# POOL loads its own token rows, and the first stack of queries and keys comes unit by unit (a transformer block on one Trainium2 core)

## The chip, the cores and the metric

The kernel runs on one core of a Trainium2 chip. Five engines work side by side: PE (TensorE: matmul, with its weight load shown as PEld), DVE (VectorE), ACT (ScalarE), POOL (GpSimd) and SP (SyncE, which here only waits and issues transfers). Each works through its own instructions in program order and waits on semaphores. The metric is the device time of one execution in microseconds (us).

## The reference

A LayerNorm over 2,048 tokens of width 256 feeds two branches, and the block adds both to the input: `x + A(xn) + F(xn)`.

- A, called the token part here, is attention between the 16 heads of one and the same token: `q`, `k`, `v` are three projections, for every token the 16 x 16 products of its heads, a causal mask, a softmax over heads, and the weighted sum of `v`.
- F is a transformer block: RMS norm, q/k/v with bias and rotary position, causal attention over the 2,048 tokens in 16 heads of 16, output projection, a second RMS norm, then a mixture of 8 experts of width 176 (the best two of each token) and a shared expert of width 704 with a sigmoid gate.

```python
xn = _layernorm(x)
x = x + _L0_attn_ref(xn, Wq, Wk, Wv) + _L0_ffn_ref(xn, ...)
# _L0_attn_ref, per token:
A = einsum('blhd,blgd->blhg', q, k); A = where(causal, A, -inf)
out = einsum('blhg,blgd->blhd', softmax(A), v)
```

## The kernel before, in words

The order of every engine's work is written out by hand, and semaphores join the engines. There are four stretches.

**Projections (to about 90 us).** 16 tiles of 128 tokens are normalised, turned and projected on PE. For each tile POOL and DVE rotate queries and keys (`rt1`, `roped`), PE turns them (`turn_q`), and ACT and DVE split them into a high and a low half (`sth`, `stl`). SP writes the halves to DRAM (`qk_out`, into `sq`) and reads them back as a stack: `qs[0]` and `ks[0]` hold, for the first group of four heads, high and low halves on different partitions, put there by 12 transfers (`stack_part`, L703). `ka_out` and `aq_out` store the token part's rows into `sa`. The stack of the first 1,024 columns (`FIRST_COLS`, two units of 512) is loaded during the last tiles; PE's first maximum piece waits for it on `stk_first`.

**Ahead work (to about 140 us).** `AHEAD_WORK` mixes the last two turns of queries, the values' projection and the first 79 maximum pieces.

**The attention loop (to about 680 us).** A unit is one group of four heads and one chunk of 512 queries (16 units); a step is one block of 128 keys of one unit, 160 steps. In each step PE computes scores (`st`, L1933), ACT takes the exponential (`pt`, L1247, two per step), and PE weighs the values (`o`, L1952). Between these PE computes the scores once more for later units (the maximum pieces, `mx`, L1838), DVE takes their maxima (L1453), and SP writes the negated maxima of each unit back into the stack (`neg_out`, L717), for which the unit's first scores wait.

Two more jobs run beside the loop, one turn of each every 8.5 steps (`token_step`):

- The token part, 16 tiles: SP loads a tile's rows (`load_a`, L767, into one of two buffers `ain`), POOL multiplies them (`products`, L985), DVE sums them (`alog`, L1494), POOL masks (`amask`, L992), DVE takes maxima (`amx`, L1499), POOL subtracts (`ashift`, L996), ACT takes the exponential (`aexp`, L1280, eight steps after `token_step`), POOL multiplies by the values and adds in a tree (`avp`, L1004 and L1022) and adds the result into `res` (L1036, signalled by `a_done`). The products of tile t + 1 are computed within tile t.
- The split of 17 slices of the expert weights, called weight stages: SP loads a stage (`mraw`, L832, one step after `token_step`; it waits on `w_out` until the store of two stages before has landed), ACT copies the high half (`hi_of_stage`, L1232, six steps after), POOL subtracts for the low half at the end of its token tile (`lo_of_stage`, L1043), and SP stores both halves (`wsp`, L837, sixteen steps after).

SP's loop over steps sends, for each step: negated rows, context stores, stack parts of the next group, then stage loads, stage stores, shared weights, and last `load_a`. A wait in any of them holds all that follow.

**Routing and experts (to the end).** Slices of the shared expert (`gate_up`, `down`) alternate with the next chunks' projection, norm and routing (`PREPARE`); the chunk's normalised rows are written by ACT (`normalise`, L1216) and turned on PE (`turn_h0`, L1865). Within a slice `run_side(n, ..., True)` runs ahead of the slice's own Silu and `run_side(n, ..., False)` behind it. Then follow 39 blocks of expert rows.

Of the kernel before, what the change touches and what calls it, by code (L numbers as in the profile page):

```python
# [29 lines left out]
NT = T // P  # L30
CH = 512
# [116 lines left out]
def token_step(n):  # L148
    return TOKENS_FROM + 17 * n // 2


def split_step(n, after):
    return token_step(n) + after


RAW_AT = {split_step(n, 1): n for n in range(NIC)}
HI_AT = {split_step(n, 6): n for n in range(NIC)}
OUT_AT = {split_step(n, 16): n for n in range(NIC)}
SHARED_AT = {NS - 10: 0, NS - 9: 1, NS - 6: 2, NS - 5: 3, NS + 1: 4, NS + 2: 5}

# [68 lines left out]
AHEAD_WORK = ahead_work()  # L229
FIRST_TILES = FIRST_COLS // P  # L230
CLEAR_FROM = 4


def block_program(nc, x, wproj, bqkv, wln, wo, wr, wmoe, consts, sel, out, sq, sa, sx, sn, sc, sz):
# [7 lines left out]
    with ExitStack() as ctx:  # L242
# [388 lines left out]

        def run_side(step, do, banked):
            for at, w, c in SIDE:
                if at == step and (w in BANKED or (w, c) == ("weights", NCH - 1)) == banked:
                    do(w, c)

        def factors_of(t):
# [7 lines left out]
        def _(sp):  # L645
# [43 lines left out]
            def stack_part(g, n, cols, landed):  # L689

                if n == STACK_PARTS:
                    sp.wait_ge(sz_out, 16)

                    sp.dma_start(qs[g % 2][2 * KROWS:2 * KROWS + 2, :, :, :].bitcast(F32), sz).then_inc(landed, 16)
                    return
                b, e = n // 2 % 3, n % 2
                rows = slice(KROWS * e + HD * b, KROWS * e + HD * b + HD)
                if n < STACK_PARTS // 2:
                    piece, base, into = (0, 0, 1)[b], 0, qs[g % 2][rows, :, e, cols]
                else:  # L700
                    piece, base, into = (0, 1, 0)[b], D, ks[g % 2][rows, :, cols]
                src = sq[piece][base + 64 * g:base + 64 * g + 64, cols].rearrange("(s e d) n -> e d s n", s=2, e=2)
                sp.dma_start(into.bitcast(F32), src[e]).then_inc(landed, 16)  # L703
# [17 lines left out]
            for t in range(NT):  # L721
                if t >= 3:
                    qk_out(t - 3)
                ka_out(t)
                if t == FIRST_TILES + 2:
                    for par in range(2):
                        sp.wait_ge(sq_out[par], 32 * FIRST_TILES // 2)
                    sp.wait_ge(k_ones, 1)
                    sp.wait_ge(q_zero[0], 1)
                if FIRST_TILES + 2 <= t < FIRST_TILES + 8:  # L730
                    for n in range(2):
                        stack_part(0, 2 * (t - FIRST_TILES - 2) + n, slice(0, FIRST_COLS), stk_first)
            qk_out(NT - 3)
            for par in range(2):
                sp.wait_ge(sq_out[par], 32 * (FIRST_TILES + 4) // 2)
            sp.wait_ge(stk_first, 16 * STACK_PARTS)
            load_stack(0, slice(FIRST_COLS, FIRST_COLS + CH), stk_first)
            for kind, n in AHEAD_WORK:
                if kind == "q":
# [21 lines left out]
            for par in range(2):  # L761
                sp.wait_ge(sa_out[par], 2 * 16 * (NT // 2))

            def load_a(t):
                if t >= 2:
                    sp.wait_ge(a_done, t - 1)
                sp.dma_start(ain[:, t % 2, :], sa[t]).then_inc(a_in[t % 2], 16)  # L767


            sp.wait_ge(sx_out, 16 * NCH)  # L770
            sp.wait_ge(v_done, NT)
            sp.wait_ge(mm_va, NT)
            load_a(0)
            load_a(1)
            next_a = 2

            sp.dma_start(ks[1][2 * KROWS:P, :, :].bitcast(F32), ks[0][2 * KROWS:P, :, :].bitcast(F32)).then_inc(stk_in[1], 16)
            for part in range(STACK_PARTS // 2, STACK_PARTS):
# [18 lines left out]
            for s in range(-1, NS + 3):  # L797
                for kind, u in TURNS.get(s - 1, []) if s > 0 else []:
                    if kind == "neg":
                        neg_out(u)  # L800
                for u in range(NU):
                    if s == UNIT_LAST[u] + 3:
                        g, c = UNITS[u]
                        sp.wait_ge(ctx_ready, u + 1)
                        sp.dma_start(sc[:, 4 * c:4 * c + 4, 64 * g:64 * g + 64], ctxs[:, u % 2, :, :]).then_inc(ctx_out[u % 2], 16)
                for g in range(2, NG):
                    at = s - (UNIT_LAST[(g - 1) * NCH - 1] + 3)
                    if at == 0:

                        sp.wait_ge(av_done, UNIT_LAST[(g - 1) * NCH - 1] + 1)  # L810
                    if 0 <= at <= STACK_PARTS:
                        stack_part(g, at, slice(0, T), stk_in[g % 2])
                if s == EARLY_AT - 3:

                    sp.wait_ge(av_done, STACKS_FREE)
                    sp.dma_start(woraw[:, :, :], wo.rearrange("(k p) n -> p k n", p=P)).then_inc(ws_in, 16)
                    sp.wait_ge(wr_zero, 1)
                    sp.dma_start(wrraw[:, :, 0:NR], wr.rearrange("(k p) n -> p k n", p=P)).then_inc(ws_in, 16)

                    for i in range(2):  # L820
                        sp.wait_ge(ctx_out[i], 16 * sum(u % 2 == i for u in range(NU - NCH + 1)))
                    load_chunk(0)
                if s == NEXT_AT + 6:

                    sp.wait_ge(ctx_out[1], 16 * sum(u % 2 == 1 for u in range(NU - NCH + 2)))
                    sp.wait_ge(sd_read, side_use["proj_b", 0] + 1)
                    load_chunk(1)
                if s in RAW_AT:
                    n = RAW_AT[s]
                    if n >= 2:  # L830
                        sp.wait_ge(w_out[n % 2], 32 * (n // 2))
                    sp.dma_start(mraw[:, n % 2, :, :], wmoe[ORDER[n]].rearrange("p (a n) -> p a n", a=6)).then_inc(m_in[n % 2], 16)  # L832
                if s in OUT_AT:
                    n = OUT_AT[s]
                    sp.wait_ge(m_lo, n + 1)
                    for k, src in enumerate((mhi[:, n % 2, :, :].bitcast(F32), mraw[:, n % 2, :, :])):
                        sp.dma_start(wsp[k, ORDER[n]].rearrange("p (a n) -> p a n", a=6), src).then_inc(w_out[n % 2], 16)  # L837
                if s in SHARED_AT:
                    i = SHARED_AT[s]
                    if i == 0:  # L840
                        sp.wait_ge(a_done, NT)
                    if i == NSH - 2:
                        for k in range(2):
                            sp.wait_ge(w_out[k], 32 * len(range(k, NIC, 2)))
                    load_shared(i)
                if next_a < NT and s == token_step(next_a - 1):
                    load_a(next_a)
                    next_a += 1

# [44 lines left out]
        def _(pool):  # L896
# [92 lines left out]
            def token_tile(m, par, last_tile=False):  # L989
# [44 lines left out]
                pool.wait_ge(a_tree, t * TREE_ALL + issued + 1)  # L1034
                rt = res[:, bass.ds(t, 1), :].rearrange("p a d -> p (a d)")
                pool.tensor_tensor(rt, rt, ascl[:, :, :].rearrange("p h d -> p (h d)"), ALU.add).then_inc(a_done, 1)  # L1036
                lo_of_stage(t, par)

            def lo_of_stage(n, par):

                pool.wait_ge(m_hi, n + 1)
                raw = mraw[:, par, :, :]
                pool.tensor_tensor(raw.bitcast(F32R), raw, mhi[:, par, :, :].bitcast(F32), ALU.subtract).then_inc(m_lo, 1)  # L1043

            products(0, 0, 0)
            token_tile(0, 0)
            token_tile(0, 1)
# [706 lines left out]
        def _(pe):  # L1754
# [64 lines left out]
            def max_piece(i, bank):  # L1819
                u, r, pairs, e, k0, w, diagonal = PIECES[i]  # L1820
                g, c = UNITS[u]
                if i == 0:

                    pe.wait_ge(stk_first, 16 * 12)
                    pe.wait_ge(cst_bf, 1)
                    pe.wait_ge(x_lo, NT)
                    pe.wait_ge(e_qk, NT - 1)
                if i == PIECE_END[FIRST_COLS // CH - 1]:

                    pe.wait_ge(stk_first, 2 * 16 * 12)  # L1830
                if i == PIECE_END[FIRST_COLS // CH] or i > 0 and UNITS[PIECES[i - 1][0]][0] != g:

                    pe.wait_ge(stk_in[g % 2], 16 * (12, 13, 25, 26)[g])
                q0 = c * CH + r * P
                if i >= AHEAD and len(pairs) == 1:
                    diagonal = False
                for n, pair in enumerate(pairs):
                    last = pe.matmul(bank[:, n * w:(n + 1) * w], qs[g % 2][:, pair, e, q0:q0 + P],  # L1838
                                     ks[g % 2][:, pair, k0:k0 + w], start=n == 0, stop=not diagonal and n == len(pairs) - 1)
                if diagonal:  # L1840

                    over = bank[:, 0:len(pairs) * w].rearrange("p (n k) -> p n k", k=w)[:, :, w - P:w]
                    last = pe.matmul(over, identb[:, :], mmaxb[:, :].unsqueeze(1).broadcast_to([P, len(pairs), P]), start=False, stop=True)
                last.then_inc(mx_ready, 1)
# [317 lines left out]
```

## Time and profile before

| | us |
|---|---|
| Median of 3 runs | 914.24 (913.32 to 915.19) |
| The profiled execution, its own time | 921.41 |
| Its span, first to last instruction | 919.6 |
| Busy in the span: PE / PEld | 823.7 / 540.5 |
| Busy: DVE / ACT / POOL | 650.0 / 472.2 / 544.7 |
| Mean granted clock of PE | 0.959 of full speed |

Busy times of different engines overlap. In the rows, "A <- B" names who was waited for, a number in brackets is the engine's idle time right before the instruction, L is a line of the kernel, SPq and POOLq are transfers being issued, and "DMA" as a releaser means that the waiting engine needed a transfer to land.

### The profile page before, as it was taken

To read this page: it belongs to the slowest core of one execution; us is meant where nothing else is said; L and a number is where in the kernel's file an instruction comes from. 1 tells how busy PE (TensorE), PEld (TensorE's weight loads), DVE (VectorE), ACT (ScalarE), POOL (GpSimd) and SP (SyncE) were. 2 spreads that over 40 slices of the span, in tenths; PEclk is the share of its full clock that TensorE was granted. 3 is DMA by queue.
4 is the path that set the end of the run, shared out by engine and by line. 5 is a ranking of instruction groups with operands and counts; after the bars stand their busy time and mean duration, and the time that the engine had idled before them with its cause. 6 is when DMAs were issued, how large, how long until landed. Compare 5 with 4: busy or idle time off the path is not lost.

```text
span 919.6 us, 15752 instructions
## 1 busy us (share of the span) xinstructions
PE 823.7 (90%) x4909; PEld 540.5 (59%) x4909; DVE 650.0 (71%) x1378; ACT 472.2 (51%) x781; POOL 544.7 (59%) x625
## 2 busy tenths in 40 slices
PE   4896999999898699998979979899989999899996
PEld 3675765545454345454535535445568888788885
DVE  6765997888988497888867947946535566456645
ACT  3442226655556446565545646566754343466641
POOL 7995432678877585788686786755140533234434
PEclk9998999999999799999988988999999999999999
DMA  6468579336338842446962201131379911333318
GB/s 223 161 193 241 185 133 156 104 96 193 82 84 182 169 116 83 122 132 116 208 140 76 69 35 41 70 114 55 125 240 234 241 49 49 86 112 98 105 42 268
DMA packets 98604, 120.25 MB, mean 131 GB/s; under 512 B 15607, under 2 KB 79162, under 8 KB 97338
## 3 DMA queue, kind: packets, MB, share of 16 engines
q1 hardware_dynamic: 77438, 92.88, 38.0%
q10 hardware_dynamic: 17680, 17.97, 8.1%
q0 software_dynamic: 3408, 8.43, 2.6%
q8 instruction: 41, 0.67, 0.3%
q14 instruction: 37, 0.30, 0.1%
HBM read 57.66 MB, written 61.71 MB: 130 GB/s over the span
## 4 chain that ended last, share of the span: by engine, by line
PE 38%; issue 25%; POOL 22%; DVE 5%; DMA 4%; ACT 3%; SPq 2%; POOLq 0%; DVEq 0%; ACTq 0%
POOL qkp L985 6%; PE mx L1838 4%; PE o L1952 4%; PE st L1933 4%; POOL avp L1022 3%; POOL avp L1004 2%; DMA ain<-sa 2%; PE pg L2041 2%; POOL mraw L1043 2%; PE pu L2030 1%; DVE mxp L1453 1%; POOL rt L932 1%; PE pg L2042 1%; PE pg L2043 1%; POOL rt L937 1%
## 5 line engine op out<-in xcount | busy, mean ns | idle before, releaser
L1247 ACT ACTIVATE pt<-st 128x1024 f32<-128x1024 f32 (+3 forms) x320 | 274.6, 894 | 161.5 <-PE st L1933 91.3
L1453 DVE TENSOR_REDUCE mxp<-mx 128x1 f32<-128x512 f32 (+1 forms) x468 | 288.5, 662 | 93.2 <-PE mx L1838 73.7
L1838 PE MATMUL mx<-ks,qs 128*128 128x512 f32 (+3 forms) x640 | 229.7, 413 | 17.3 <-DMA ks<-sq 7.3
L1933 PE MATMUL st<-qs,ks 128*128 128x512 f32 (+3 forms) x640 | 197.2, 393 | 31.2 <-ACT pt L1247 26.3
L1838 PEld LDWEIGHTS mx<-ks,qs 128*128 128x128 f32 x640 | 115.0, 193 | 148.3 <-DVE mxp L1453 83.1
L1952 PE MATMUL o<-pt,v 128*17 128x512 f32 (+3 forms) x1280 | 153.7, 553 | 0.0
L1933 PEld LDWEIGHTS st<-qs,ks 128*128 128x128 f32 x640 | 114.4, 197 | 66.1 <-ACT pt L1247 46.2
L1004 POOL TENSOR_TENSOR avp<-aexp,ain 128x256 f32<-128x256 f32 (+1 forms) x64 | 79.9, 1281 | 74.6 <-ACT aexp L1280 74.6
L985 POOL TENSOR_TENSOR qkp<-ain 128x256 f32<-128x256 f32 (+1 forms) x64 | 97.3, 1554 | 27.3 <-DMA ain<-sa 27.3
L1022 POOL TENSOR_TENSOR avp<-avp 128x128 f32<-128x128 f32 (+2 forms) x144 | 92.8, 674 | 0.0
L1110 POOL DMA_INDIRECT yrows<-xin,rows x39 | 38.3, 981 | 70.2 <-ACT xin L1332 70.2
L1450 DVE CUSTOM_DVE_ANT_0 mx<-mx,mmaxw 128x512 f32<-128x512 f32 (+1 forms) x108 | 65.7, 647 | 10.1 <-PE mx L1838 9.8
L1090 POOL DMA_INDIRECT hrows<-rows,slots x32 | 32.6, 1020 | 51.4 <-issue 37.0
L1494 DVE TENSOR_REDUCE alog<-qkp 128x16 f32<-128x256 f32 (+1 forms) x64 | 50.7, 798 | 0.0
L1952 PEld LDWEIGHTS o<-pt,v 128*17 128x17 f32 x1280 | 21.4, 96 | 42.9 <-issue 24.8
L1290 ACT ACTIVATE th<-pg 128x512 f32<-128x512 f32 x24 | 14.4, 598 | 57.9 <-PE pg L1759 52.4
L1682 DVE TENSOR_TENSOR th<-th,pu 128x512 f32<-128x512 f32 x24 | 16.5, 688 | 38.3 <-PE pu L1759 36.2
L1938 PE MATMUL st<-mstb,identb 128*128 128x128 bf16 x256 | 37.7, 230 | 0.0
L1043 POOL TENSOR_TENSOR mraw<-mraw,mhi 128x768 fp32r<-128x768 f32 x17 | 31.3, 1844 | 9.4 <-ACT mhi L1232 9.4
L1729 DVE TENSOR_TENSOR act_l<-side,act_h 88x256 fp32r<-88x256 f32 x39 | 16.4, 421 | 25.4 <-ACT act_h L1338 25.4
L1192 ACT ACTIVATE nmr<-mx 8x512 f32<-8x512 f32 x16 | 9.4, 587 | 44.8 <-PE mx L1911 44.8
L964 POOL TENSOR_TENSOR v<-qksb,bias 128x256 f32<-128x256 f32 x16 | 11.7, 735 | 34.1 <-ACT qksb L1170 34.1
(252 smaller groups left out, 1612.5 us busy)
## 6 DMA issues: line engine op xcount, KB each, us to landing
hrows<-pad ACTq DMA_DIRECT2D x17, 1032.0 KB, 7.7
mraw<-wmoe SPq DMA_DIRECT2D x17, 384.0 KB, 4.1
wsp<-mhi SPq DMA_DIRECT2D x17, 384.0 KB, 5.3
wsp<-mraw SPq DMA_DIRECT2D x17, 384.0 KB, 7.0
ain<-sa SPq DMA_DIRECT2D x16, 384.0 KB, 3.3
rows<-hrows SPq DMA_DIRECT2D x39, 129.0 KB
qs<-sq SPq DMA_DIRECT2D x18, 256.0 KB
ks<-sq SPq DMA_DIRECT2D x18, 256.0 KB
```

Of the source, the lines that this page charges most:

```text
L985: last = pool.tensor_tensor(qkp[b][:, :, :, :], q.unsqueeze(2).broadcast_to([P, 4, n, HD]), k.unsqueeze(1).broadcast_to([P, 4, n, HD]), AL ...
L1004: pool.tensor_tensor(avp[b][:, :, :, :], aexp[:, 4 * b:4 * b + 4, 0:n].unsqueeze(3).broadcast_to([P, 4, n, HD]), vv.unsqueeze(1).broadcast ...
L1022: pool.tensor_tensor(dst, lo, hi, ALU.add).then_inc(a_tree, 1)
L1043: pool.tensor_tensor(raw.bitcast(F32R), raw, mhi[:, par, :, :].bitcast(F32), ALU.subtract).then_inc(m_lo, 1)
L1110: pool.indirect_dma_start(yrows, bass.IndirectOffsetOnAxis(blk[b % 8][:, D + 1:ROW].bitcast(mybir.dt.uint32), 0), ysb[b % 3], None, bounds ...
L1247: act.activation(pt[:, s % 2, pr, :, off:CH], st[pr][:, :, off:CH], ACT.Exp).then_inc(exped, 1)
L1450: dve.tensor_tensor_reduce(bank[:, 0:w], bank[:, 0:w], mmaxw[:, CH - w:CH], 1.0, 3.0 * NEG, ALU.add, ALU.max, mxp[:, u % 2, r, pairs[0]:pa ...
L1453: dve.tensor_reduce(mxp[:, u % 2, r, pairs[0]:pairs[-1] + 1, e, k0 // CH], bank[:, 0:w * len(pairs)].rearrange("p (s k) -> p s k", k=w), A ...
L1494: ins = dve.tensor_reduce(alog[:, 4 * kind:4 * kind + 4, 0:4 * (kind + 1)], qkp[kind][:, :, :, :], AX.X, ALU.add)
L1838: last = pe.matmul(bank[:, n * w:(n + 1) * w], qs[g % 2][:, pair, e, q0:q0 + P], ks[g % 2][:, pair, k0:k0 + w], start=n == 0, stop=not dia ...
L1933: last = pe.matmul(st[pr][:, e, off:CH], ks[g % 2][:, pr, kb * P:(kb + 1) * P], qs[g % 2][:, pr, e, c * CH + off:(c + 1) * CH], start=True ...
L1952: last = pe.matmul(o[32 * j:32 * j + VC, off:CH], v[:, kb, 4 * g + j, :], pt[:, s % 2, j // 2, j % 2, off:CH], start=(kb == 0), stop=(kb = ...
```

## The change

Four edits:

1. `load_a` leaves SP. POOL issues the first two tiles' loads itself ahead of its first products, and the load of tile t + 2 right after tile t has been added into `res`, after waiting for that addition and before `lo_of_stage`.
2. The first 1,024 columns of the first stack are loaded as two units of 512 columns, 24 transfers of half the size: three with each projected tile from tile 8 on, unit 0 in tiles 8 to 11, unit 1 in tiles 12 to 15. SP waits for unit 0 to land before it issues unit 1. PE waits for each unit only at that unit's first piece.
3. ACT copies a stage's high half nine steps after `token_step` where it was six; the last stage stays at six.
4. In the expert stretch ACT writes a chunk's normalised rows ahead of the slice's Silu.

```diff
-HI_AT = {split_step(n, 6): n for n in range(NIC)}
+HI_AT = {split_step(n, 9 if n < NIC - 1 else 6): n for n in range(NIC)}
+STACK_AT = 8
 # run_side
-                if at == step and (w in BANKED or (w, c) == ("weights", NCH - 1)) == banked:
+                if at == step and (w in BANKED or w == "normalise" or (w, c) == ("weights", NCH - 1)) == banked:
 # SP, projections
-                if t == FIRST_TILES + 2:
-                    for par in range(2):
-                        sp.wait_ge(sq_out[par], 32 * FIRST_TILES // 2)
-                    sp.wait_ge(k_ones, 1)
-                    sp.wait_ge(q_zero[0], 1)
-                if FIRST_TILES + 2 <= t < FIRST_TILES + 8:
-                    for n in range(2):
-                        stack_part(0, 2 * (t - FIRST_TILES - 2) + n, slice(0, FIRST_COLS), stk_first)
+                unit, part = divmod(t - STACK_AT, 4)
+                if unit in (0, 1):
+                    if part == 0:
+                        for par in range(2):
+                            sp.wait_ge(sq_out[par], 32 * 2 * (unit + 1))
+                        if unit == 0:
+                            sp.wait_ge(k_ones, 1)
+                            sp.wait_ge(q_zero[0], 1)
+                        else:
+                            sp.wait_ge(stk_first, 16 * STACK_PARTS)
+                    for n in range(3):
+                        stack_part(0, 3 * part + n, slice(unit * CH, (unit + 1) * CH), stk_first)
...
-            sp.wait_ge(stk_first, 16 * STACK_PARTS)
+            sp.wait_ge(stk_first, 2 * 16 * STACK_PARTS)
 # SP, loop
-            def load_a(t):
-                if t >= 2:
-                    sp.wait_ge(a_done, t - 1)
-                sp.dma_start(ain[:, t % 2, :], sa[t]).then_inc(a_in[t % 2], 16)
...
-            load_a(0)
-            load_a(1)
-            next_a = 2
...
-                if next_a < NT and s == token_step(next_a - 1):
-                    load_a(next_a)
-                    next_a += 1
 # POOL, token_tile, behind the addition into res
+                if not last_tile and at_least(NT - 3, t if isinstance(t, int) else 0):
+
+                    pool.wait_ge(a_done, t + 1)
+                    pool.dma_start(ain[:, par, :], sa[bass.ds(t + 2, 1), :, :].rearrange("a p d -> p (a d)")).then_inc(a_in[par], 16)
                 lo_of_stage(t, par)
 # POOL, ahead of the first tile
+            for t in range(2):
+                pool.dma_start(ain[:, t, :], sa[t]).then_inc(a_in[t], 16)
             products(0, 0, 0)
 # PE, max_piece
-                if i == PIECE_END[FIRST_COLS // CH - 1]:
+                if i in PIECE_END[0:FIRST_COLS // CH]:
 
-                    pe.wait_ge(stk_first, 2 * 16 * 12)
+                    pe.wait_ge(stk_first, (PIECE_END.index(i) + 2) * 16 * 12)
```

## Rows read from the trace of the kernel before

**Rows 1.** Waits of SP's queue: total us, times, longest us.

```profile
SPq L767 <- POOL res L1036: 267.4, 14, 33.2
...
SPq L832 <- DMA wsp<-mraw: 7.6, 1, 7.6
```

**Rows 2.** Timeline of PE: start us, us, instructions, idle before and releaser.

```profile
84.85 0.69 PE L1838 MATMUL mx<-ks,qs 128*128 128x128 f32 x2 [7.27 <-DMA ks<-sq]
...
88.32 1.06 PE L1774 MATMUL qt<-cid,rt 128*128 128x128 f32 x4
...
315.70 1.22 PE L1933 MATMUL st<-qs,ks 128*128 128x512 f32 x2 [6.72 <-ACT pt L1247]
...
466.83 1.22 PE L1933 MATMUL st<-qs,ks 128*128 128x512 f32 x2 [4.71 <-ACT pt L1247]
...
548.33 2.08 PE L1933 MATMUL st<-qs,ks 128*128 128x512 f32 x4 [4.68 <-DMA qs<-nmr]
```

**Rows 3.** Waits of ACT, whole run.

```profile
ACT mhi L1232 <- DMA mraw<-wmoe: 18.8, 4, 7.8
```

**Rows 4.** Timeline of SP's queue, near 302 and near 544 us.

```profile
302.68 0.65 SPq L832 DMA_DIRECT2D mraw<-wmoe  x1
...
543.72 0.32 SPq L767 DMA_DIRECT2D ain<-sa  x1
...
544.56 2.41 SPq L717 DMA_DIRECT2D qs<-nmr  x4
```

**Rows 5.** Timeline of ACT: five exponentials of the token part, one negated row.

```profile
204.17 0.40 ACT L1280 ACTIVATE aexp<-ashift 128x256 f32<-128x256 f32 x1
...
287.89 0.42 ACT L1280 ACTIVATE aexp<-ashift 128x256 f32<-128x256 f32 x1
...
319.59 0.41 ACT L1280 ACTIVATE aexp<-ashift 128x256 f32<-128x256 f32 x1
...
529.84 0.41 ACT L1280 ACTIVATE aexp<-ashift 128x256 f32<-128x256 f32 x1
...
537.23 0.59 ACT L1192 ACTIVATE nmr<-mx 8x512 f32<-8x512 f32 x1 [1.76 <-PE mx L1911]
...
559.80 0.42 ACT L1280 ACTIVATE aexp<-ashift 128x256 f32<-128x256 f32 x1
```

**Rows 6.** Windows: length, busy PE, PEld, DVE, ACT, POOL; clock, DMA share, GB/s.

```profile
316.00:324.00 8.00, 8.00 (x32) 4.05 (x31) 4.26 (x8) 4.74 (x6) 3.93 (x4) 0.65 0.97 221
468.00:472.00 4.00, 4.00 (x15) 1.43 (x14) 1.38 (x2) 2.35 (x3) 1.23 (x2) 0.52 0.52 190
548.00:560.00 12.00, 11.19 (x45) 5.23 (x46) 3.12 (x6) 7.12 (x9) 5.33 (x4) 0.62 0.06 18
```

**Rows 7.** Lines L767 and L1090: ns minimum, median, maximum; landing of L767.

```profile
L767 SPq DMA_DIRECT2D ain<-sa x16: 319/320/433, 142.6 to 573.8; - x16
...
DMA to landing us min/median/max: 2.9/3.3/9.5
...
L1090 POOL DMA_INDIRECT hrows<-rows,slots x32: 969/974/1452, 675.6 to 784.0; - x32
```

**Rows 8.** Timeline of POOL.

```profile
81.57 1.26 POOL L937 TENSOR_TENSOR rt<-rt 128x512 f32<-128x512 f32 x1
...
217.91 1.84 POOL L1043 TENSOR_TENSOR mraw<-mraw,mhi 128x768 fp32r<-128x768 f32 x1
...
227.01 0.62 POOL L996 TENSOR_TENSOR ashift<-amask,amx 128x256 f32<-128x256 f32 x1
```

**Rows 9.** Line L1280: ns minimum, median, maximum; first and last start.

```profile
L1280 ACT ACTIVATE aexp<-ashift x16: 398/410/420, 175.5 to 615.2; 128x256 f32<-128x256 f32 x16
```

**Rows 10.** Waits of DVE and PE, whole run; of ACT, 663 to 790 us.

```profile
DVE amx L1499 <- POOL amask L992: 13.9, 2, 7.3
...
PE side L1865 <- ACT rows L1216: 4.6, 2, 2.3
...
ACT rows L1216 <- POOL rms L1073: 2.4, 1, 2.4
```

## The prediction

> **What bounds the kernel now.** I read the waits of SP's queue first. The largest wait of the whole program stands there: `load_a` (L767) held SP for 267 us in 14 waits, each until POOL had added a token tile into `res` [rows 1]. SP is one queue in program order, so what stands behind `load_a` is late too. Does anybody on the path wait for it? The timeline of PE answers. Between 142 and 640 us PE is almost never idle; its three long holes are 6.72 us before 315.70, 4.71 before 466.83 and 4.68 before 548.33. A fourth, 7.27 us before 84.85, lies ahead of the first maximum piece [rows 2]. PE, and with it ACT and DVE, stand in these holes, so they are the path. In between PE paces the loop, and I count an edit only if it shortens a hole or makes a new one.
>
> Who makes the holes? The two that end with ACT's `pt` come from `hi_of_stage`: ACT waited 18.8 us in 4 times (longest 7.8) for a weight stage that had not landed [rows 3]. That load, `mraw<-wmoe`, went out at 302.68, straight behind a `load_a` [rows 4]. The hole at 548 is the same queue: ACT had the negated rows of unit 12 ready at 537.23 + 0.59 = 537.8 [rows 5], but SP was inside `load_a` until 543.72 and sent them at 544.56 [rows 4]. So SP held them 6.7 us.
>
> A hole costs twice. The granted clock afterwards was 0.65 over 316 to 324, 0.52 over 468 to 472 and 0.62 over 548 to 560, with PE busy nearly throughout [rows 6]: a mixture of 2.4 and 1.2 GHz. Lost: 8 x 0.35 = 2.8, 4 x 0.48 = 1.9, 12 x 0.38 = 4.6, together 9.3 us.
>
> **The change, part by part.**
>
> *POOL loads its token rows.* The 14 waits leave SP. Stage loads, negated rows, stack parts and `wsp` stores then wait only for their own producers. SP's next wait in each stage is `w_out` ahead of a stage load, until the store of two stages before has landed; the one time nothing covered it, it took 7.6 us [rows 1]. Behind it stand stage n's load and later negated rows. That store goes out as soon as POOL has split the older stage, about 13 steps after that stage's token step, while the new stage's copy comes 26 steps after it. I cost this wait at nothing, covered by those 13 steps; without the cover it is 7.6 us a stage. The holes 6.72 + 4.71 + 4.68 = 16.1 us and the 9.3 us of clock go: 25.4 us gross.
>
> On POOL a launch is added to 14 tiles, after a wait for its own `res` addition, and two before the loop. No plain POOL transfer is in the trace. Bounds from rows: SP's issue, 0.32 us, and the indirect POOL transfers, 0.97 to 1.45 us [rows 7]; nearest is the indirect one, so with the wait I take 1.2 us. Behind the launch on POOL stand `lo_of_stage`, `amask` and the next products; DVE waits for `amask`, ACT for `ashift`. Landing takes 3.3 us now, up to 9.5 behind SP's stack parts [rows 7]; on POOL's queue it no longer queues behind those.
>
> What does the token chain then allow? From one exponential to the next `ashift` it needs 227.01 + 0.62 - 204.17 = 23.5 us [rows 5, 8], with a landing wait of about half a microsecond in it. The launch hides in that wait, so the floor of a period becomes about 24.0 us. Today a period is (615.2 - 175.5) / 15 = 29.3 us [rows 9]. Without the holes it is 29.3 - 25.4 / 15 = 27.6, above the floor. Two periods, though, get shorter than the floor: 319.59 - 287.89 = 31.7, less 6.7 and some 2 of slow clock, is 23.0; 559.80 - 529.84 = 30.0, less 4.7 and 4.6, is 20.7 [rows 5]. ACT will wait 1.0 and 3.3 us for `ashift` there. DVE already waits for `amask` twice, 13.9 us [rows 10]; a launch makes each some 1.2 longer, and part reaches PE. I deduct 6 us: the loop gives 25.4 - 6 = 19.4.
>
> *First stack unit by unit.* PE now waits until 84.85 for 12 transfers of 1,024 columns, and has turned the last query tile at 88.32 + 0.7 = 89.0 [rows 2]. Afterwards piece 0 needs only the first 512 columns, issued four tiles earlier. What is late next is POOL's rope: tile 15 is rotated at 81.57 + 1.26 = 82.8 [rows 8], so its turn ends near 83.4: 89.0 - 83.4 = 5.6 us earlier. SP pays: 12 more transfers at 0.32 to 0.43 us of issue [rows 7], 4 to 5 us over eight tiles, and a wait that unit 0 has landed, with the query stores of tiles 10 and 11 behind it, which ACT and DVE wait for. Cover: PE waits for the rope anyway. I deduct 1: 4.6 us (bounds 1 and 7.3).
>
> *High half three steps later.* The same 17 copies, none added. POOL needs a stage's high half only in `lo_of_stage`, which began at 217.91, 13.7 us after that tile's exponential at 204.17 [rows 5, 8]; the copy now follows the exponential by one step. Nothing, hidden by POOL's tree; without that cover POOL waits a step, 29.3 / 8.5 = 3.4 us. If SP stayed late, this alone would still give the stage load three steps, 10 us, more.
>
> *Normalised rows in front of a slice.* PE waits for them twice, 4.6 us [rows 10]. At slice 0 they come before the Silu and its table load: about 1 us. For the last chunk ACT itself waits 2.4 us for POOL's `rms` [rows 10], which the edit doesn't move, so nothing is won, and the slice's Silu waits as well; PE reaches that activation's product two slices on, so I cost it at nothing (2 us if the cover is gone). Together 1 us, bounds -2 and 4.6.
>
> *Sum.* 19.4 + 4.6 + 1 = 25 us. The profiled execution took 921.41 us around its span of 919.6, so it would take 896.4. The median of the three runs is 914.24, 7.2 less; I take the same 25 off it: **889 us**.
>
> **A rule that speaks against it.** The indirect launches on POOL ran at 0.97 us with a worst case of 1.45 while DVE worked beside them [rows 7]. The Trainium skill (SBUF — State Buffer, section Who interferes with whom) says that a DMA sent from GpSimd is starved of descriptor writes while VectorE is in a two-port mode, and that sending it from SP or ACT removes this; the page has one case of 620 ns growing to 3,100. By that ratio a launch would be an estimated 4.9 us, and the gain would fall to about 12 us, the first rival's case. By the row it stays at 1.2 us and the gain at 25.
>
> **The rivals.**
>
> 1. *The launch eats the gain: the token chain becomes a bound.* The floor is 22.8 us plus the launch (24.0 - 1.2). At 5 us it is 27.8: the two short periods lose 4.8 + 7.1 = 11.9, and the other 13, whose mean is (439.7 - 25.4 - 23.0 - 20.7) / 13 = 28.5, about half a microsecond each as an estimate, 6 more. With 1 for DVE's waits the loop gives 25.4 - 18.9 = 6.5, the whole 12: 902 us. For it: POOL's waits of today leave only 29.3 - 24.0 = 5.3 us in a period. Against: no launch in the trace took over 1.45.
>
> 2. *Slower.* The same mechanism further on: above a floor of 29.3 + 5.6 / 15 = 29.7, that is a launch of 6.9 us, the loop loses more than all else gives. At 8 us: 15 x (30.8 - 29.3) - 5.6 = 17 slower, 931. For it: the wait for `a_done` drains POOL ahead of each launch, and the address depends on the loop's register, which no row shows on a plain transfer. Against: the same 1.45.
>
> 3. *The change doesn't do what it says.* The holes close and open again elsewhere: every maximum piece still waits for DVE, and SP can stick at `w_out` instead. Then only the first stack is left, less its price: 912 to 915.
>
> **How the numbers follow.** Forecast (880 to 898) 0.58; rival 1 (898 to 910) 0.19; more than forecast, below 880, because fewer holes also lift the clock elsewhere, 0.08; rival 3 0.06; rival 2 0.09. The range 878 to 908 holds the forecast, most of rival 1 and a part of the third case. A difference under 0.2% (1.8 us) counts as none: the three runs differ by that much. Faster 0.58 + 0.19 + 0.08 = 0.85, same 0.06, slower 0.09.
>
> **What would show it.** Right: no wait of SP for POOL's `res`; ACT's copy of a stage never waits for its load; PE's first piece begins near 78 us; no hole of over 3 us in PE inside the loop, and no window there near half clock; POOL's launches near 1 us. Wrong: launches of 3 us or more; ACT's exponential of the token tile waiting for `ashift` in many tiles; DVE's `amx` waiting in more than two or three; PE waiting for query stores near 80 us; SP waiting long at `w_out` with negated rows behind it.

## The result, and the profile after

The changed kernel took 918.38 us (median of 20 runs, 912.10 to 925.20) against 912.48 us for the kernel before (20 runs on the same chips, 907.91 to 916.77). The ratio is 1.0065 with a 95% interval of 1.0042 to 1.0088: 0.65% or 5.9 us slower, where 889 us and "faster" were forecast.

The two profiled executions must not be compared by their totals. The one of after took 912.55 us, below its median; the one of before took 921.41 us, above all 20 runs of before in this comparison. So I compare waits and stretches. Where I give a kernel's distance from before in microseconds it is (ratio - 1) x 913.

Much of what was to be seen is there. The largest waits of SP's queue after (total us, times, longest us):

```profile
SPq L718 <- ACT nmr L1191: 166.1, 13, 24.5
SPq L801 <- DVE ctxs L1481: 160.0, 16, 24.1
SPq L828 <- DMA wsp<-mraw: 64.1, 12, 9.6
```

SP waits no more for POOL's additions of token tiles into `res` [rows 1]: it now stands at its own producers. ACT's copy of a weight stage waits for no load, against 18.8 us before [rows 3], and the hole that came from late negated rows is gone [rows 2]. But ACT's waits have new entries:

```profile
ACT aexp L1279 <- POOL ashift L989: 20.3, 4, 9.5
ACT rows L1215 <- POOL rms L1072: 10.9, 4, 4.9
```

The first is as large as the wait that went. PE's timeline shows what that does (start, us, then the idle time ahead and its releaser):

```profile
77.70 0.42 PE L1837 MATMUL mx<-ks,qs 128*128 128x128 f32 x2
...
157.16 0.80 PE L1837 MATMUL mx<-ks,qs 128*128 128x512 f32 x1 [5.30 <-DVE mxp L1452]
...
326.57 1.22 PE L1932 MATMUL st<-qs,ks 128*128 128x512 f32 x2 [6.97 <-ACT pt L1246]
...
447.38 0.62 PE L1932 MATMUL st<-qs,ks 128*128 128x256 f32 x2 [4.17 <-ACT pt L1246]
...
743.94 1.11 PE L1864 MATMUL side<-cid,rows 128*128 128x128 f32 x4 [3.23 <-DVE place L1617]
```

The first maximum piece starts at 77.70 instead of 84.85. In the loop three holes of 6.72, 4.71 and 4.68 us [rows 2] have become three of 5.30, 6.97 and 4.17 us, and the last chunk has one of 3.23 us that before did not have. The granted clock falls behind them, as it did before in the loop [rows 6]; the first three windows below are of the kernel after, the last is the kernel before in the same place of its last chunk (window, length, busy PE, PEld, DVE, ACT, POOL; clock, DMA share, GB/s):

```profile
152.00:160.00 8.00, 2.84 (x9) 1.32 (x12) 3.53 (x8) 1.71 (x2) 4.06 (x3) 0.63 1.01 145
318.00:332.00 14.00, 7.03 (x27) 2.96 (x27) 4.77 (x14) 4.91 (x6) 12.86 (x12) 0.63 0.48 146
...
740.00:748.00 8.00, 4.69 (x16) 3.81 (x17) 3.73 (x11) 3.97 (x6) 2.51 (x5) 0.57 0.05 17
...
751.00:759.00 8.00, 7.67 (x42) 6.91 (x42) 3.83 (x9) 3.63 (x6) 5.38 (x7) 0.79 0.19 66
```

**The largest new hole, followed back.** After, SP's queue first (start, us spent in sending, tile), then a store on ACT's queue, POOL, the landing time of POOL's one load, and ACT:

```profile
299.84 2.76 SPq L704 DMA_DIRECT2D ks<-sq  x6
...
306.32 0.54 ACTq L1237 DMA_DIRECT2D hrows<-pad  x1
...
306.75 0.58 POOL L1033 DMA_DIRECT2D ain<-sa  x1 [0.67 <-POOL res L1029]
...
318.61 5.97 POOL L978 TENSOR_TENSOR qkp<-ain 128x256 f32<-128x256 f32 x4 [8.72 <-DMA ain<-sa]
...
DMA to landing us min/median/max: 11.8/11.8/11.8
...
325.19 0.42 ACT L1279 ACTIVATE aexp<-ashift 128x256 f32<-128x256 f32 x1 [9.46 <-POOL ashift L989]
```

SP, no longer held, sends a stage load at 299.43 and six parts of a key stack from 299.84 on, 7 us before POOL launches its load. ACT's queue adds a store of 1,032 KB, which fills padding rows, 0.43 us before it. The load lands 11.8 us after its launch, POOL's products wait 8.72 us for it, and `ashift` is late. The attention's own exponentials stand behind ACT's `aexp` in program order, so PE stands too. From the launch until the load landed the DMA engines were full (same columns as the windows above):

```profile
307.00:318.60 11.60, 11.16 (x65) 5.99 (x65) 9.22 (x18) 6.34 (x7) 2.87 (x3) 1.00 1.00 184
```

With the old order, here in the kernel that moves only the high half (below), the load goes out first, and ACT's store (301.71) and the six parts follow:

```profile
301.50 0.32 SPq L767 DMA_DIRECT2D ain<-sa  x1
...
303.07 5.85 SPq L703 DMA_DIRECT2D ks<-sq  x6
...
305.10 6.13 POOL L985 TENSOR_TENSOR qkp<-ain 128x256 f32<-128x256 f32 x4 [1.15 <-DMA ain<-sa]
...
DMA to landing us min/median/max: 3.5/3.5/3.5
```

The other two holes in the loop have the same form, without a store of ACT ahead. The load that POOL launches at 427.2, with three parts sent from 425.82 on, lands after 12.3 us. The first two, ahead of the loop, are launched at 140.5 and 141.3 beside seven stack transfers that SP sends from 139.77 on, and land after 9.5 and 13.2 us; DVE gets its products late, which is the hole at 157.16. POOL's launch itself is cheap: the row of its fourteen launches is

```profile
L1033 POOL DMA_DIRECT2D ain<-sa x14: 582/582/587, 193.2 to 565.7; - x14
...
DMA to landing us min/median/max: 3.1/3.5/12.3
```

**The last chunk.** ACT, then DVE, ahead of PE's hole at 743.94:

```profile
738.23 1.71 ACT L1215 ACTIVATE rows<-rows,rms 128x256 f32<-128x256 f32 x4 [4.90 <-POOL rms L1072]
...
741.24 0.60 ACT L1289 ACTIVATE th<-pg 128x512 f32<-128x512 f32 x1
...
741.87 0.69 DVE L1681 TENSOR_TENSOR th<-th,pu 128x512 f32<-128x512 f32 x1 [5.14 <-ACT th L1289]
...
743.66 0.22 DVE L1617 TENSOR_TENSOR place<-side,oh 128x64 f32<-128x64 f32 x1
```

The normalised rows wait 4.90 us for POOL's `rms`. The slice's Silu now stands behind them, so DVE waits 5.14 us for it, and behind DVE's product stands `place`, which reads the bank into which PE is to turn the second half of the rows. PE starts that turn 0.28 us after `place` began.

### The profile page after: what moved, and what is told of

It is laid out like the page before. It is cut to its first block, busy times and chain, and to the rows that moved or that the text cites. A ratio compares the mean times of both kernels' runs of the same rounds, so it can differ in the third digit from the quotient of the medians.

```text
span 910.9 us, 15785 instructions
## 1 busy us (share of the span) xinstructions
PE 818.5 (90%) x4908; PEld 537.7 (59%) x4909; DVE 648.9 (71%) x1378; ACT 470.5 (52%) x781; POOL 554.9 (61%) x641
## 4 chain that ended last, share of the span: by engine, by line
PE 42%; POOL 23%; issue 19%; DVE 6%; DMA 5%; ACT 3%; SPq 1%; POOLq 0%; DVEq 0%; ACTq 0%
PE mx L1837 6%; PE o L1951 6%; POOL qkp L978 6%; PE st L1932 5%; POOL rt L925 3%; POOL avp L1015 2%; POOL rt L930 2%; DMA ain<-sa 2%; POOL avp L997 2%; PE pg L2040 2%; DVE mxp L1452 2%; DMA sa<-qksb 2%; PE pu L2029 2%; PE pg L2041 1%; PE pg L2042 1%
## 5 line engine op out<-in xcount | busy, mean ns | idle before, releaser
L1932 PE MATMUL st<-qs,ks 128*128 128x512 f32 (+3 forms) x640 | 193.9, 388 | 25.7 <-ACT pt L1246 25.5
L1932 PEld LDWEIGHTS st<-qs,ks 128*128 128x128 f32 x640 | 112.4, 193 | 59.9 <-ACT pt L1246 45.2
L1728 DVE TENSOR_TENSOR act_l<-side,act_h 88x256 fp32r<-88x256 f32 x39 | 16.4, 420 | 25.4 <-ACT act_h L1337 25.4
L925 POOL TENSOR_TENSOR rt<-qksb,crot 128x256 f32<-128x256 f32 x32 | 28.0, 896 | 5.9 <-DVE qksb L1397 4.2
```

The lines of the kernel that those rows point to most:

```text
L925: last = pool.tensor_tensor(dst[:, :, :, f, :], src[:, :, :, 1 - f, :], sn_t[:, :, f, :].unsqueeze(2).broadcast_to([P, 2, H, 8]), ALU.mult)
L1932: last = pe.matmul(st[pr][:, e, off:CH], ks[g % 2][:, pr, kb * P:(kb + 1) * P], qs[g % 2][:, pr, e, c * CH + off:(c + 1) * CH], start=True ...
```

## The experiments

All were timed against the kernel before. The theories: *burst*, the gain went into late landings, because SP sends stack parts sooner once it is not held in front of them; *launch*, POOL's wait and launch cost the token chain too much (the first two rivals of the forecast).

| kernel | median us | ratio, 95% interval | us |
|---|---|---|---|
| only_pool | 914.89 | 1.0031 (1.0003 to 1.0060) | +2.8 |
| only_units | 910.28 | 0.9971 (0.9942 to 1.0001) | -2.6 |
| only_hi | 899.91 | 0.9852 (0.9811 to 0.9893) | -13.5 |
| only_norm | 919.21 | 1.0074 (1.0046 to 1.0103) | +6.8 |
| pool_hi | 917.05 | 1.0025 (0.9993 to 1.0056) | +2.3 |
| pool_hi_hold | 908.98 | 0.9939 (0.9911 to 0.9967) | -5.6 |
| hi_probe | 896.22 | 0.9823 (0.9791 to 0.9855) | -16.2 |
| hi_units | 898.31 | 0.9826 (0.9795 to 0.9858) | -15.9 |
| hold_stack | 895.81 | 0.9786 (0.9739 to 0.9832) | -19.5 |
| norm_but_last | 914.03 | 0.9997 (0.9965 to 1.0029) | -0.3 |
| hi_units_late | 892.43 | 0.9765 (0.9707 to 0.9822) | -21.5 |
| no_norm | 911.96 | 0.9995 (0.9971 to 1.0018) | -0.5 |

### The four parts, each alone

**only_pool**: the kernel before with the hunks of `load_a` and of POOL's two `dma_start` lines.

> This is the kernel before with one part of the change: POOL launches its own token loads. The recorded forecast prices that part at -19 us. The theory now (burst): the load keeps its price at launch but lands late, because SP, no longer held in front of it, sends a stack's twelve transfers earlier and they are in flight when POOL launches; the waits for the conversion of the weight stage stay near zero, and in their place ACT waits for POOL's shifts some 20 us in 3 or 4 tiles. Then this part alone is worth -3 to +4 us. If POOL's launches themselves were dear, POOL would lose over 1 us a launch against before and every period would be longer; the trace of after with 0.58 us a launch speaks against it.

Measured +2.8 us. ACT's stage wait is gone, its wait for the shifts is there, and PE has one hole longer than any of before's loop:

```profile
ACT aexp L1274 <- POOL ashift L984: 21.7, 4, 12.1
```

```profile
331.88 1.22 PE L1927 MATMUL st<-qs,ks 128*128 128x512 f32 x2 [9.58 <-ACT pt L1241]
```

So the part that was to bring most brings nothing, as burst has it. Launches took 582 to 587 ns here as well.

**only_units**: the kernel before with the hunks of the first stack.

> The kernel before with the first stack loaded unit by unit alone. Recorded forecast: -4.6 us (bounds -7.3 to -1): PE's first piece starts near 79 instead of 85 and the hole of 7.27 us there splits into waits of 1 to 2 us. Rival: the time won at the start is given back at the end of the loop, since POOL's chain and not PE sets it; then -1 to 0 us.

-2.6 us, and the interval holds the forecast 4.6 as well as nothing. The first piece started at 78.48. How much of the 6 us at the start reaches the end, this run does not settle.

**only_hi**: one line.

```diff
-HI_AT = {split_step(n, 6): n for n in range(NIC)}
+HI_AT = {split_step(n, 9 if n < NIC - 1 else 6): n for n in range(NIC)}
```

> The kernel before with the high half of stages 0 to 6 put three steps later, SP keeping the token loads. Recorded forecast: 0 us on top of the other parts. Theory now: alone it does what the first part was to do, it takes ACT's 18.8 us of waits for the weight stage out of ACT's order, and since SP's token load stays ahead of the stack's transfers nothing is landed later: -6 to -12 us. Rival: the stage's low half and its store go three steps later as well, SP waits longer for its rows and PE's holes move by a step: 0 us.

-13.5 us, a little past the expected bound. ACT's wait for a stage is gone, no wait for the shifts over 2.5 us takes its place, and one long hole is left in the loop, the one of the negated rows, with SP still holding them behind its load:

```profile
526.25 1.99 PE L1933 MATMUL st<-qs,ks 128*128 128x512 f32 x4 [4.70 <-DMA qs<-nmr]
```

```profile
521.61 0.32 SPq L767 DMA_DIRECT2D ain<-sa  x1
521.97 0.43 SPq L832 DMA_DIRECT2D mraw<-wmoe  x1
522.45 2.41 SPq L717 DMA_DIRECT2D qs<-nmr  x4
```

**only_norm**: `or w == "normalise"` in `run_side`.

> The kernel before with the normalised rows in front of a slice alone. Recorded forecast: -1 us (bounds -2 to +4.6). Theory now: the last slice's Silu stands behind POOL's last statistics, DVE takes it late and with it the bank of ranks, and PE waits some 3 us more in the last chunk while its clock falls: +3 to +5 us.

+6.8 us, more than the +3 to +5 expected. PE's 3.23 us for `place` are there, at 753.50:

```profile
753.50 1.11 PE L1865 MATMUL side<-cid,rows 128*128 128x128 f32 x4 [3.23 <-DVE place L1618]
```

The four add up to -6.5 us, and the changed kernel is at +5.9: two of the parts must hinder each other.

### Do the loads undo the high half's gain?

**pool_hi**: the hunks of only_pool and only_hi together.

> The first and the third part together: POOL's own loads, and the high half three steps later. Measured alone they were +2.8 and -13.5 us. Burst theory: the third part's gain is the removal of ACT's waits for the weight stage, which POOL's loads remove as well, while the late loads stay; so together -1 to +4 us, as POOL's loads alone. Rival, parts add up: -11 us.

+2.3 us, with ACT waiting 23.6 us for the shifts. With POOL's loads the later copy is worth nothing, since these loads have already taken away the wait that it removes.

**hi_probe**: is it the launch? SP keeps the loads; POOL launches one more that nobody reads.

```diff
+                if not last_tile and at_least(NT - 3, t if isinstance(t, int) else 0):
+                    pool.wait_ge(a_done, t + 1)
+                    pool.dma_start(probe[:, bass.ds(t, 1), :], sa[bass.ds(t + 2, 1), :, 0:8].rearrange("a p d -> p a d")).then_inc(probe_in, 16)
                 lo_of_stage(t, par)
```

> The high half alone with SP's loads, and at the place of the change's launch POOL waits for its own addition and launches a load of 8 elements a row into a buffer that nobody reads (14 times, extra work). It prices the wait and the launch alone. If POOL's token chain sets the period, 14 times 1.3 us (0.58 launch, 0.7 wait) is 18 us and the time is near +4 us; if it is covered, it stays within 3 us of the high half alone, -10 to -16 us.

-16.2 us, no slower than only_hi, though POOL spent 8.4 us in the launches and 9.2 us in the waits ahead of them (count, busy us, mean ns, idle us):

```profile
L1041 POOL DMA_DIRECT2D probe<-sa x14 | 8.4, 601 | 9.2 <-POOL res L1038 9.2
```

The theory *launch* falls: wait and launch are covered. POOL's waits for its token loads shrink from 25.5 us (only_hi) to 17.2.

**pool_hi_hold**: SP stands again in each place of `load_a`, now until POOL's load has landed.

```diff
+                if next_a < NT and s == token_step(next_a - 1):
+                    sp.wait_ge(a_in[next_a % 2], 16 * (next_a // 2 + 1))
+                    next_a += 1
```

> As pool_hi, but SP stands again where it used to send the token load, now until POOL's load has landed, so that no stack transfer that SP sends after that point is in flight beside it. Burst theory: loads land near 3 us, ACT's wait for the shifts goes, and the time is that of the high half alone, -10 to -16 us. Rival, it is POOL's launch itself or the load's place on POOL's queue that costs: it stays within 3 us of pool_hi.

-5.6 us: 8 us better than pool_hi, but 8 short of only_hi. The late landings are gone (POOL's longest wait for `ain` is 4.3 us instead of 11.6). So neither expectation was met. What is missing was not foreseen by either theory: SP, held until the landing, sends negated rows later still. ACT had those of one unit ready at 522.89 + 0.59 = 523.5; SP sent them at 533.83 and PE stood 8 us:

```profile
533.83 2.41 SPq L717 DMA_DIRECT2D qs<-nmr  x4
```

```profile
537.38 1.22 PE L1933 MATMUL st<-qs,ks 128*128 128x512 f32 x2 [8.07 <-DMA qs<-nmr]
```

**hold_stack**: so SP is held only ahead of stack parts (with units and the high half, without the fourth part).

```diff
                 if next_a < NT and s == token_step(next_a - 1):
-                    sp.wait_ge(a_in[next_a % 2], 16 * (next_a // 2 + 1))
+                    if any(-9 < s - UNIT_LAST[(g - 1) * NCH - 1] - 3 <= STACK_PARTS for g in range(2, NG)):
+                        sp.wait_ge(a_in[next_a % 2], 16 * (next_a // 2 + 1))
                     next_a += 1
```

> POOL's own loads, units and the high half (the change without its fourth part), with SP waiting for POOL's load to land only where it then sends a stack's transfers: the first two loads and those of tokens 5, 6, 10 and 11. SP is free everywhere else. Burst theory: the four late loads go and SP still sends its rows early, so -13 to -19 us, the time of high half and units together or better. Rival, the loads land late or cost POOL for another reason: it stays where the full hold was, -3 to -8 us.

-19.5 us. At the place of the largest hole POOL launches at 303.29, its products wait 4.07 us, and the six parts follow at 311.28:

```profile
310.50 6.11 POOL L985 TENSOR_TENSOR qkp<-ain 128x256 f32<-128x256 f32 x4 [4.07 <-DMA ain<-sa]
```

```profile
311.28 2.77 SPq L704 DMA_DIRECT2D ks<-sq  x6
```

This load still took 7.1 us to land, though SP's queue had sent nothing for 13 us; ACT's 1,032 KB store went out just ahead of it:

```profile
302.86 0.54 ACTq L1244 DMA_DIRECT2D hrows<-pad  x1
...
303.29 0.58 POOL L1040 DMA_DIRECT2D ain<-sa  x1 [0.67 <-POOL res L1036]
...
DMA to landing us min/median/max: 7.1/7.1/7.1
```

PE's hole behind it is 2.48 us. So ACT's store has a share in the late landing of the largest hole; with stack parts and a stage load sent ahead as well, the load took 11.8 us in the change and 14.5 in no_norm. At 427.2 in the change the load had been in flight for 7.5 us before ACT's next store went out (434.79), so there a late landing needs no store. Inside the loop only one other is over 2 us, 2.52 us for DVE's `nmt`, which every kernel here has.

**no_norm**: the same kernel without any hold, that is the change less its fourth part.

> The change without its fourth part (POOL's loads, units, high half), the twin of hold_stack without the hold. If the parts are as measured so far (POOL's loads with the high half +2.3, units -2.6), -2 to +1 us, and the difference to hold_stack, some 19 us, is the price of the late loads. Rival: the fourth part costs less in company than alone (+6.8), then the changed kernel's +6 us stays: +3 to +6 us.

-0.5 us. Nothing else differs between the two, so six waits of SP, for the first two loads and four later ones, are worth 19 us (0.9995 against 0.9786). no_norm's largest hole is again 9.66 us, behind ACT's `pt` at 331.65. Against the changed kernel it also prices the fourth part in company: 1.0065 - 0.9995, 6.4 us.

### Can both be had?

**hi_units**: second and third part, SP keeping the loads.

> The second and third part together, without POOL's loads and without the normalised rows in front. Alone -2.6 and -13.5 us. Theory: places far apart (start and loop), so they add up to -14 to -17 us, faster than both kernels. Rival: once ACT never waits in the loop POOL's chain sets its end and the 2.6 us are given back: -11 to -13.5 us.

-15.9 us, close to the sum of -2.6 and -13.5. The one hole over 3 us left in its loop is 4.72 us at 521.38, for negated rows.

**hi_units_late**: the same, with POOL's loads for tokens 12 to 15 only, behind the last stack part.

```diff
-                if next_a < NT and s == token_step(next_a - 1):
+                if next_a < 12 and s == token_step(next_a - 1):
...
-            with pool.Fori(1, NT // 2 - 1) as m:
+            with pool.Fori(1, 5) as m:
                 token_tile(m, 0)
                 token_tile(m, 1)
+            for t in range(10, NT - 2):
+                token_tile(t // 2, t % 2, loads=True)
```

> High half and units, with SP's loads for tokens 0 to 11 and POOL's for tokens 12 to 15, which come after the last stack transfer. In high half and units alone one hole of 4.7 us is left in the loop, near 522, where SP stands at the load of token 14 and sends the neg rows late. Theory: POOL's loads are free where no stack transfer is in flight, so that hole goes and the time is 3 to 6 us under that of high half and units, -18 to -22 us. Rival: the end of the loop is set by POOL's own chain, and the 4.7 us come back as a wait for it; -13 to -17 us.

-21.5 us, the fastest of all, faster than both given kernels. The negated rows that hi_units sent at 517.56 went out at 512.46, and of PE's holes over 2 us in the loop only the one for `nmt` is left. Its interval overlaps those of hold_stack and hi_units; what each does in the loop is read from their holes.

**norm_but_last**: is the fourth part's price in the last chunk?

```diff
-                if at == step and (w in BANKED or (w, c) == ("weights", NCH - 1)) == banked:
+                if at == step and (w in BANKED or w == "normalise" and c < NCH - 1 or (w, c) == ("weights", NCH - 1)) == banked:
```

> The kernel before with the normalised rows in front of a slice for chunks 1 and 2, the last chunk's staying behind. Theory: the whole price of the fourth part, +6.8 us measured, stands in the last chunk, where POOL's statistics come late; so -1 to +2 us. Rival: part of it is in the earlier chunks, where ACT's Silu stands behind the rows in any case; then +2 to +5 us.

-0.3 us: yes. The wait for `place` is gone, and of the chunk's turns only the old wait stays:

```profile
748.37 1.23 PE L1865 MATMUL side<-cid,rows 128*128 128x128 f32 x8 [2.28 <-ACT rows L1216]
```

## Why the prediction was wrong, by its own steps

*What bounds the kernel* was right in which engine waits for which transfer, and for the hole of the negated rows in the reason as well. For the two holes behind ACT's `pt` it was half right: the stage loads did stand behind a `load_a`, but most of ACT's wait was their landing. Before, ACT's two longest waits, and the DMA share (1.04) while the first of these loads was in flight:

```profile
313.89 0.84 ACT L1232 ACTIVATE mhi<-mraw 128x768 fp32r<-128x768 f32 x1 [7.78 <-DMA mraw<-wmoe]
...
465.02 0.84 ACT L1232 ACTIVATE mhi<-mraw 128x768 fp32r<-128x768 f32 x1 [6.62 <-DMA mraw<-wmoe]
...
302.70:313.90 11.20, 5.86 (x37) 2.92 (x33) 5.26 (x10) 2.55 (x4) 8.20 (x7) 0.89 1.04 222
```

The loads were sent at 302.68 and 453.42 and took 11.2 and 11.6 us, against a median of 4.1. ACT wanted the first at 313.89 - 7.78 = 306.1; landing in 4.1 us it would have come at 306.8. In only_hi the same load again took 9.4 us, and ACT, three steps later, does not wait for it.

only_hi removes the two that came from ACT's wait for a stage and wins 13.5 us; POOL's loads for the last four tokens remove the third and win some 5.6 us more (hi_units to hi_units_late; their intervals overlap). Together 19.1 us, where the forecast took 25.4 gross and 19.4 net. The gross was read from one profile, with holes of 16.1 us; the profile of only_units, which leaves the loop as it was, has 5.44, 3.56 and 4.69, together 13.7.

*POOL loads its token rows* is where it failed, in one sentence: "on POOL's queue it no longer queues behind those". True of the queue, but not of what the queue leads to. The load then shared the DMA engines with the stack parts, and the step's other half, that SP freed sends these parts earlier, was listed as a gain and not followed to whom it collides with. Holding SP had put each load ahead of the parts. The row behind the sentence was also misread: the 9.5 us "behind SP's stack parts" [rows 7] are those of the load sent at 451.75. SP had sent no part since 433.20; ACT's 1,032 KB store went out at 450.43, and four parts and a stage load followed from 452.11 on. The term was forecast as 19.4 us gained and measured as 2.8 lost alone and, beside the units and the high half, as 15.4 lost (hi_units -15.9, no_norm -0.5). The Trainium skill (DMA: Bandwidth & Descriptors, section Issuing engines are not separate DMA queues) says that transfers started by different engines run on the same 16 DMA engines and interleave there. The trace agrees: with those engines 1.00 busy from 307 to 318.6 us, POOL's load took 11.8 us.

The price of launch and wait was right, 0.58 + 0.67 = 1.25 us for the forecast's 1.2. The deduction of 6 us for periods that become too short did not show where it can be read alone: hi_probe, with wait and launch in all fourteen tiles, is no slower than only_hi. There the hole of the negated rows stays, though, so only the first of the two short periods arises. In hold_stack both do: ACT waits 9.3 us for the shifts in three tiles, 4.95 of them behind the load that landed in 7.1 us, and PE has one hole of 2.48 us. Of the rule weighed in the forecast, starved launches under VectorE's two-port mode, nothing is seen in fourteen launches of 582 to 587 ns. Whether VectorE was in such a mode beside any of them the trace does not say, so the rule is not tested.

*High half three steps later* was costed at nothing, "hidden by POOL's tree". That hides the price, which was right, but the step also had a gain that the forecast saw ("would still give the stage load three steps, 10 us, more") and did not price. Alone it is the strongest of the four, 13.5 us; with POOL's loads it has nothing left to win.

*First stack unit by unit*: the mechanism was right (first piece at 77.70, then two waits for POOL's rope, 1.91 and 1.57 us); 4.6 us forecast, 2.6 measured with an interval that holds both.

*Normalised rows in front of a slice* was mis-sized, 1 us gained against 6.4 to 6.8 lost, outside its bound of 2. "PE reaches that activation's product two slices on" looked at the product alone. What decided is DVE's order: `place` stands behind the Silu's product there, and PE needs its bank at once. The 3.23 us of PE and a clock of 0.57 over 740 to 748 follow, where before had 0.79 in the same place, behind the hole of 2.3 us that both have [rows 10]. Together they are an estimated 3.23 + 8 x (0.79 - 0.57) = 5.0 us; the other 1.4 to 1.8 are not located.

*The rivals.* The third came nearest: the holes closed and opened again elsewhere, and without the fourth part the kernel stands at 911.96 us, just under its 912 to 915. Its place was wrong. SP does stand at `w_out`, 64.1 us in 12 waits, with no hole of PE behind it; the holes are at ACT's `aexp`. The chance given to it, 0.06, was too low, since nothing in the forecast asked what else is on the DMA engines at each landing. Slower came by the fourth part on top.

What stays open: how the 11.8 us divide between SP's parts, the stage load sent with them and ACT's store, which hold_stack gives only in part; and in which way they delay the load, by taking turns on each DMA engine or by a smaller share for POOL's queue. Both would give the landings seen, and no run tells them apart.

## What to carry to other kernels

A wait that holds a queue also sets the order and the spacing of all that is behind it: before removing it, list what will be sent earlier, on every queue what else is in flight then, and which small, urgent transfer it will meet. A wait for a transfer is first split into the time until it was sent and the time that it took to land. If a wait comes from an operation that stands too early in an engine's order, moving that operation (one line here, 13.5 us) is tried before moving the transfer. And an operation put in front of another is costed along each engine's order down to the banks and buffers that it frees, not only to the reader of its own result.

## What the runs showed of the hardware

A plain token load launched by POOL cost its engine 582 to 589 ns in the fourteen launches of the six kernels that had them all in the loop, less than the indirect ones (969 at least [rows 7]). The first plain load that POOL launched in a kernel cost 819. The same load of 384 KB landed in 3.1 us at best (after) and in 14.6 at worst (pool_hi, launched at 309.56, six stack parts and ACT's store sent ahead of it). With ACT's 1,032 KB store just ahead and nothing from SP's queue for 13 us it landed in 7.1 (hold_stack, 303.29).
